# Graph convolution with a pair-routed feed-forward: tiles of 128 rows instead of 256

## The diff under test

- Tiles and rests have 128 rows instead of 256. The table gives 128 tiles and 28 rests, 156 jobs; it begins with the fourth step (5 tiles) instead of the eighth, and gives 8 tiles per step from then on. The first tile is set into phase 23 (as the job two ahead of it; its layer 1 in phase 25), two tiles into each phase from phase 27 on. After the phases come 69 jobs instead of 64.
- Layer 1 is one f32 matmul per half of an expert everywhere. The split of its operands into two fp32r parts, for jobs after the phases, is gone, with the second copy of W1 in SBUF and in the table of weights. A weight load is 289 KB; before it was 289 KB for tiles in phases and 417 KB after them.
- Both halves of both experts of a tile lie in one PSUM bank, and two tiles take turns with the banks. GELUs raise one semaphore per tile, not one per expert.
- SyncE reads the three numbers of a tile in one group of loads, and the rows and weights of a tile are requested together. Rows of 24 tiles, weights of 8 and outputs of 16 fit (before 14, 5 and 11 of 256 rows).
- VectorE's router work of a step (`choose`, then `rows` and `assign`) lies in three phases instead of two (`weigh`, `choose`, `rows` and `assign`), so row numbers and the table come one phase later; the statistics of the inputs move to other phases.

```diff
-    Q = 2 * P
-    CAP = NTOK + Q
+    CAP = NTOK + P
...
-    NB = 5
-    NX = 14
-    NO = 11
-    SOON = 5
+    NB = 8
+    NX = 24
+    NO = 16
+    RING = 8
+    SOON = 4
     PADS = 4
     LEAD = 16
-    BEGIN = 10
-    AHEAD = 2
+    BEGIN = 11
...
-
-    FULL = NTOK // Q
+        return max(0, -(-(n - L * (P - 1)) // P))
...
     upto = {s: full_tiles(T * P * (s + 1)) for s in range(FIRST, S - 1)}
-    upto[S - 1] = FULL
+    upto[S - 1] = NTOK // P
...
 
-    FULLS, RESTS = "full", "rest"
-    jobs = [(FULLS, d) for d in range(upto[S - 2])]
-    late = [(FULLS, d) for d in full_of(S - 1)]
-    rests = [(RESTS, l) for l in range(L)]
-    jobs += rests[:2]
-    for n in range(len(late)):
-        jobs.append(late[n])
-        lo, hi = [2 + (L - 2) * m // len(late) for m in (n, n + 1)]
-        jobs += rests[lo:hi]
+    FULL, REST = "full", "rest"
+    jobs = [(FULL, d) for d in range(EARLY)]
+    late = upto[S - 1] - EARLY
+    for l in range(0, L, PADS):
+        jobs += [(FULL, EARLY + d) for d in range(late * l // L, late * (l + PADS) // L)]
+        jobs += [(REST, l + i) for i in range(PADS)]
...
+    slots = {k: [] for k in range(KP + 5)}
     for s in range(FIRST, S - 1):
         todo = [d - 2 for d in full_of(s)]
         first = N * s + BEGIN
         for i in range(N):
-            slots[min(first + i, KP + 3)] += todo[len(todo) * i // N:len(todo) * (i + 1) // N]
-    LAST = slots.pop(KP + 3) + list(range(upto[S - 2] - 2, J + 2))
+            slots[min(first + i, KP + 4)] += todo[len(todo) * i // N:len(todo) * (i + 1) // N]
+    LAST = slots.pop(KP + 4) + list(range(EARLY - 2, J + 2))
...
+            def fetch_full(d):
+
+                j = jobs.index((FULL, d))
                 s = step_of(d)
-                q = d - full_of(s)[0]
+                q, n = d - full_of(s)[0], s - FIRST
+                if q == 0:
+                    sp.wait_ge(given_ready, n + 1)
+                    for p in range(max(0, s - NR + 1), s + 1):
+                        sp.wait_ge(rows_sent[p % NR], 16 * T * (p // NR + 1))
                 if d == 0:
-                    sp.wait_ge(w_stored, 80)
-                k = d % NB
+                    sp.wait_ge(pad_stored, 16)
+                    sp.wait_ge(w_stored, 64)
+                r, lo, hi = numbers(given[q:q + 1, n, 0:3], PADROW)
+                fetch_rows(j, r)
                 if d >= NB:
-                    sp.wait_ge(y_ps, job_of[FULLS, d - NB] + 1)
-                for i in range(2):
-                    e = sp.value_load(full_job[q:q + 1, s - FIRST, 1 + i:2 + i], min_val=0, max_val=E - 1)
-                    cols = slice(B1, WT) if unsplit(j) else slice(0, W1C)
-                    sp.dma_start(wj_f[:, k, i, cols], w_table[bass.ds(e, 1), :, cols].rearrange("o p w -> p (o w)")) \
-                        .then_inc(wj_loaded[k], 16)
+                    sp.wait_ge(y_ps, jobs.index((FULL, d - NB)) + 1)
+                for i, e in enumerate((lo, hi)):
...
-            for k in range(KP + 3):
-                s = (k - 6) // N
-                if k % N == 2 and s >= 0:
-                    scatter(s, range(SOON if k < KP else T))
+            for k in range(KP + 4):
+                s = (k - 7) // N
+                if k % N == 0 and s >= 0:
+                    scatter(s, range(SOON))
                 if k % N == 0 and k >= N:
                     norm_pow(k // N - 1)
-                    if k >= 2 * N:
-                        scatter(k // N - 2, range(SOON, T))
+                    if s >= 0:
+                        scatter(s, range(SOON, T))
                 if k % N == 1 and k >= N and k // N + 1 < S:
                     degree_pow(k // N + 1)
-                for _ in range([0, 3, 1, 1][k % N]):
-                    if phase_of.get(sent + 2, KP + 3) < k:
+                for _ in range([0, 2, 3, 3][k % N]):
+                    if phase_of.get(sent + 2, KP + 4) < k:
                         send_out(sent)
                         sent += 1
+            scatter(S - 1, range(T))
             for j in range(sent, J):
                 send_out(j)
...
             def gelus(j):
+                act.wait_ge(hid_ps, j + 1)
+                if is_given(j):
+                    act.wait_ge(wj_loaded[place_of(j)], 32 * (jobs[j][1] // NB + 1))
+                else:
+                    act.wait_ge(b1_ready, 1)
+                if j >= 2:
+                    act.wait_ge(y_ps, j - 1)
                 for i in range(2):
-                    act.wait_ge(hid_ps, 2 * j + i + 1)
-                    if i == 0:
-                        if is_full(j):
-                            d = jobs[j][1]
-                            act.wait_ge(wj_loaded[d % NB], 32 * (d // NB + 1))
-                        else:
-                            act.wait_ge(b1_ready, 1)
-                        if j >= 2:
-                            act.wait_ge(y_ps, j - 1)
                     for c in range(C):
-                        nc.scalar.activation(h[:, j % 2, i, c], H[i][:, c * Q:(c + 1) * Q], ACT.Gelu,
-                                             bias=b1_of(j, i, c)).then_inc(gelu_done, 1)
+                        n = C * i + c
+                        last = nc.scalar.activation(h[:, j % 2, i, c, :], H[j % 2][:, n * P:(n + 1) * P], ACT.Gelu, bias=b1_of(j, i, c))
+                last.then_inc(gelu_done, 1)
 
...
-            def choose(s):
+            def weigh(s):
...
-            for k in range(KP + 3):
+            for k in range(KP + 4):
                 early, late = slots[k][:1], slots[k][1:]
                 if k < KP:
                     add_bias(k)
                 for j in early:
-                    close_job(j - 2)
-                    scale_job(j + 2)
+                    job_slot(j)
                 if 0 <= k - 1 < KP:
                     residual(k - 1)
                 if k + 1 < KP:
                     evacuate_aT(k + 1)
-                for j in early:
-                    tail_of(j + 1)
+                for j in late:
+                    job_slot(j)
                 if k < 2:
                     stats(1, k)
                     if k == 1:
                 if k % N == 0 and k >= N and k // N + 1 < S:
                     scale_inputs(k // N + 1)
                 if k % N == 1 and k >= 5:
-                    choose((k - 5) // N)
+                    weigh((k - 5) // N)
                 if k % N == 2 and k >= 6:
-                    s = (k - 6) // N
+                    choose((k - 6) // N)
+                if k % N == 3 and k >= 7:
+                    s = (k - 7) // N
                     rows(s)
                     if FIRST <= s:
-                        assign(s)
-                if k % N >= 2 and k // N + 2 < S:
+                        assign(s - FIRST, len(full_of(s)))
+                if k % N < 2 and k >= N and k // N + 2 < S:
+                    stats(k // N + 2, k % N)
+                if k % N >= 2 and k < N and k // N + 2 < S:
                     stats(k // N + 2, k % N - 2)
-                for j in late:
-                    job_slot(j)
                 if k == 2:
...
                     split_b2()
-                    for n in range(4):
-                        dve.wait_ge(w1_hi_ready, n + 1)
-                        bank = [X, H[0], H[1], Y][n]
-                        nc.vector.tensor_tensor(w1_sb[:, 2 * n:2 * n + 2, C * P:2 * C * P],
-                                                bank[:, :].rearrange("p (e n) -> p e n", e=2),
-                                                w1_sb[:, 2 * n:2 * n + 2, 0:C * P].bitcast(F32), ALU.subtract) \
-                            .then_inc(w1_lo_ready, 1)
...
             def layer1(j):
-                pe.wait_ge(x_hi_ready, j + 1)
-                if not unsplit(j):
-                    pe.wait_ge(x_lo_ready, j - upto[S - 2] + 1)
-                if is_full(j):
-                    d = jobs[j][1]
-                    pe.wait_ge(wj_loaded[d % NB], 32 * (d // NB + 1))
+                pe.wait_ge(xjT_ready, j + 1)
+                if is_given(j):
+                    pe.wait_ge(wj_loaded[place_of(j)], 32 * (jobs[j][1] // NB + 1))
+                if j >= 2:
+                    pe.wait_ge(gelu_done, j - 1)
                 for i in range(2):
-                    if j >= 1:
-                        pe.wait_ge(gelu_done, 2 * C * (j - 1) + C * (i + 1))
                     for c in range(C):
-                        bank = H[i][:, c * Q:(c + 1) * Q]
-                        if unsplit(j):
-                            last = nc.tensor.matmul(bank, w1_of(j, i, 0, c), x_f[:, j % 2], start=True, stop=True)
-                            continue
-                        nc.tensor.matmul(bank, w1_of(j, i, 0, c), x_hi[:, j % 2], start=True, stop=False)
-                        nc.tensor.matmul(bank, w1_of(j, i, 0, c), x_lo[:, j % 2], start=False, stop=False)
-                        last = nc.tensor.matmul(bank, w1_of(j, i, 1, c), x_hi[:, j % 2], start=False, stop=True)
-                    last.then_inc(hid_ps, 1)
...
```

(169 more changed lines are left out.)

149 lines of the change are left out of this document (52 added, 97 removed).

## The program it belongs to

```python
def _L0_gnn_ref(x, adjacency_matrix, W, b, alpha):
    deg = adjacency_matrix.sum(axis=-1)
    deg = jnp.where(deg != 0, deg, 1.0)
    d_inv_sqrt = deg ** (-0.5)
    norm_adj = d_inv_sqrt[:, :, None] * adjacency_matrix * d_inv_sqrt[:, None, :]
    a_plus = norm_adj + jnp.maximum(alpha[0], 1e-10) * jnp.eye(N)
    h = jnp.einsum('bnm,bmf->bnf', a_plus, x)
    return jnp.einsum('bnf,pf->bnp', h, W) + b

def _L0_ffn_ref(x, gamma, beta, Wr, br, W1, b1, W2, b2):   # E = 8 experts, K = 2, D = 128, H = 256
    xn = (x - mu) * jax.lax.rsqrt(var + EPS) * gamma + beta
    logits = jnp.einsum('bsd,de->bse', xn, Wr) + br
    top_vals, top_idx = jax.lax.top_k(logits, K)
    w = jax.nn.softmax(top_vals, axis=-1)
    w_full = jnp.einsum('bsk,bske->bse', w, jax.nn.one_hot(top_idx, E))
    for e in range(E):
        h = jax.nn.gelu(jnp.einsum('bsd,dh->bsh', xn, W1[e]) + b1[e], approximate=False)
        y_e = jnp.einsum('bsh,hd->bsd', h, W2[e]) + b2[e]
        y = y + y_e * w_full[..., e, None]
    return y

x = x + _L0_gnn_ref(_layernorm(x), adj, ...)     # x, adj: 128 graphs x 128 x 128, fp32
x = x + _L0_ffn_ref(_layernorm(x), ...)
```

## Baseline

| what | before |
|---|---|
| time, median of 3 runs (lowest to highest) | 624.82 us (622.32 to 626.94) |
| profiled execution: time, span | 624.19 us, 622.5 us |
| granted TensorE clock, mean | 0.915 of full speed |
| busy: TensorE matmul, weight load | 521.4 us, 481.5 us |
| busy: VectorE, ScalarE, GpSimd | 394.9 us, 353.6 us, 389.4 us |
| DMA | 105.43 MB, mean 169 GB/s |
| jobs: tiles of full lists, rests | 64, 28, each of 256 rows |

### Its profile

The page is one execution under the profiler, slowest core; times in us unless marked ns, Lnnn a source line. Parts: engine busy times, 40 slices in busy tenths (PEclk is TensorE's granted clock), DMA queues, the critical chain, the costliest instruction groups (busy, mean ns, idle before and its releaser), DMA issues. The chain is left out here.

```text
span 622.5 us, 14852 instructions
## 1 busy us (share of the span) xinstructions
PE 521.4 (84%) x3746; PEld 481.5 (77%) x3746; DVE 394.9 (63%) x1895; ACT 353.6 (57%) x1319; POOL 389.4 (63%) x407
## 2 busy tenths in 40 slices
PE   6686666656658898988989869999999999999992
PEld 5655555555547787877879758999999999999992
DVE  3578788888868677688776662455455545554551
ACT  2577666676537466586756533555555555555550
POOL 0606888888746376878877767655555555555553
PEclk8678787887668999999899899999999999999997
DMA  8709933443159547574463657878876776755100
GB/s 227 199 32 297 154 109 107 126 123 111 58 146 278 176 138 203 159 216 137 140 198 110 203 143 236 244 248 266 266 237 212 222 230 189 217 168 176 51 7 15
DMA packets 87340, 105.43 MB, mean 169 GB/s; under 512 B 13528, under 2 KB 65150, under 8 KB 87256
## 3 DMA queue, kind: packets, MB, share of 16 engines
q1 hardware_dynamic: 49056, 73.08, 40.6%
q0 software_dynamic: 9984, 17.61, 8.5%
q10 hardware_dynamic: 28216, 13.79, 8.5%
HBM read 78.22 MB, written 29.86 MB: 174 GB/s over the span
## 5 line engine op out<-in xcount | busy, mean ns | idle before, releaser
L446 POOL DMA_INDIRECT out_dram<-o,xj x184 | 181.7, 988 | 120.0 <-DVE o L896 78.3
L439 POOL DMA_INDIRECT pair_lists<-x1e,row_no x128 | 125.8, 983 | 66.0 <-DVE row_no L812 32.0
L891 DVE SCALAR_TENSOR_TENSOR o_part<-Y,xj 128x128 f32<-128x128 f32 x184 | 56.0, 346 | 131.9 <-PE Y L1121 131.7
L1121 PEld LDWEIGHTS Y<-wj,h 128*128 128x128 f32 x1024 | 129.0, 198 | 4.6
L1121 PE MATMUL Y<-wj,h 128*128 128x128 f32 x1024 | 129.2, 281 | 0.0
L614 ACT ACTIVATE h<-H,wj 128x256 f32<-128x256 f32 x256 | 100.9, 474 | 13.7 <-PE H L1093 10.3
L579 ACT ACTIVATE squares<-x1e 128x128 f32<-128x128 f32 x128 | 50.3, 396 | 98.3 <-DVE x1e L745 68.6
L1045 PE MATMUL UB<-V,xT 128*128 128x146 f32 x256 | 55.6, 348 | 24.3 <-ACT xT L544 23.7
L1045 PEld LDWEIGHTS UB<-V,xT 128*128 128x128 f32 x256 | 43.1, 228 | 34.5 <-ACT xT L544 32.7
L622 ACT ACTIVATE x_hi<-X 128x256 fp32r<-128x256 f32 x59 | 22.7, 385 | 82.4 <-PE X L1105 81.1
L1089 PE MATMUL H<-x_f,wj 128*128 128x256 f32 x264 | 63.5, 384 | 0.9 <-ACT h L614 0.9
(11 more groups left out here) (166 smaller groups left out, 1089.5 us busy)
## 6 DMA issues: line engine op xcount, KB each, us to landing
wj<-w_table SPq DMA_DIRECT2D x62, 417.0 KB
wj<-w_table SPq DMA_DIRECT2D x66, 289.0 KB
xj<-pair_lists SPq DMA_DIRECT2D x92, 140.0 KB, 3.0
xt<-in_x_dram ACTq DMA_DIRECT2D x26, 256.0 KB, 4.8
at<-in_adj_dram ACTq DMA_DIRECT2D x26, 256.0 KB, 5.0
pair_lists<-pad_rows SPq DMA_DIRECT2D x29, 140.0 KB, 3.1
out_dram<-o,xj POOLq DMA_INDIRECT x184
w_table<-w_sb SPq DMA_DIRECT2D x1, 2048.0 KB, 8.3
```

What stands on the lines that cost most here:

```text
L439: nc.gpsimd.indirect_dma_start(out=lists[:, :], out_offset=bass.IndirectOffsetOnAxis(ap=row_no[:, p, t:t + 1], axis=0), in_=x1e[:, p, t, : ...
L446: nc.gpsimd.indirect_dma_start(out=out_rows, out_offset=bass.IndirectOffsetOnAxis(ap=xj[:, j % NX, i, TOK:TOK + 1].bitcast(U32), axis=0), ...
L891: last = nc.vector.scalar_tensor_tensor(o_part[:, i, :], Y[:, 2 * P * i:2 * P * i + P], xj[:, m, i, GLO:GLO + 1], xj[:, m, i, 0:P], ALU.mu ...
L1121: last = nc.tensor.matmul(y[:, t, i, :], h[:, j % 2, i, c, t * P:(t + 1) * P], w2_of(j, i, c), start=False, stop=(i == 1 and t == 1 and c ...
```

## Timing with the edit

The edit cost 3.0% of the run time.

The changed kernel took 644.85 us (641.93 to 646.55, four runs) beside 624.95 us for the kernel before: a ratio of 1.0302, 95% interval 1.0272 to 1.0331. It is 3% slower, where 570 us were forecast. The profiled execution has a span of 644.8 us beside 622.5 us.

What follows compares the result with a forecast made beforehand. Weight traffic was taken to set the phases with tiles and TensorE alone the tiles after them: 391 + 25 + 145 + 12 = 573 us, stated as 570 us with a simpler start giving a few back; range 546 to 604 us.

Steps and rivals of the forecast that it cites:

- last projection of the graphs: Phases while graphs arrive: tiles begin at 125 us, then 38 phases of 7.0 us, so the last phase at 391 us.
- from there to the first job after the phases: Between the last phase of the graphs and the remaining tiles: 25 us for the emptying phases.
- the jobs after the phases: After the phases: 69 remaining 128-row tiles at 2.1 us of TensorE each, 145 us against about 235 us before.
- from the last job's transposes to the end: End of the kernel, after the tiles: 12 us.
- From about 372 us on TensorE alone is full: Kernel before, after graphs arrive: TensorE the only full engine, 341 matmul records in 40 us, 3.65 us per 256-row tile.
- Tiles from phase 25 on at 7.0 us per phase: Phases with tiles: begin at phase 25 instead of 40, at 125 us, and each of 38 phases takes 7.0 us.
- 1.8 MB per phase: Phases with tiles: doubled weights bring traffic to 1.18 + 0.59 = 1.8 MB, 6.9 us at 258 GB/s.
- 6.6 us: Kernel before, phases with one 256-row tile: (342.6 - 190.9) / 23 = 6.6 us each, against 4.37 us without tiles.
- mostly hidden: VectorE's router work in three phases makes the last rows one phase later, at little visible cost.
- The way to a slower end that the forecast named: Weight loads and ScalarE's short GELUs hold both regimes: phases 8.0 us, tiles 2.4 us, 632 us; slower overall given 0.04.

## Review

### Why the prediction was wrong

The forecast was 570 us, faster, and 644.85 us were measured, slower. The main cause is SyncE, the engine that issues the loads of rows and weights. Before it can issue the loads of a tile it reads the tile's row and expert numbers from a table and compares them with bounds. A full tile takes it 3.12 us, nearly what it took before, but a tile has half the rows and TensorE is done with it in 2.09 us. Leaving out only the comparisons, instructions that move no data, took the changed kernel from 644.85 us to 586.82 us, 6.1% below the kernel before, while the same edit in the kernel before changed nothing to speak of (ratio 0.9979).

The terms of the forecast against the trace, in us (the first job after the phases is that whose transposes come 68 jobs before the last; in the last column the kernel without comparisons; the forecast's 145 us are for 69 jobs, the measured ones for the 68 distances between them):

| term | forecast | changed kernel | without comparisons |
|---|---|---|---|
| last projection of the graphs | 391 | 397.0 | 384.5 |
| from there to the first job after the phases | 25 | 39.8 | 32.8 |
| the jobs after the phases | 145 | 188.4 | 147.1 |
| from the last job's transposes to the end | 12 | 19.7 | 19.6 |
| sum | 573 | 644.8 | 584.0 |

- **"From about 372 us on TensorE alone is full", and therefore 69 x 2.1 = 145 us.** This is the step that failed. It was true of the kernel before, though from about 390 us on (from 380 to 390 us TensorE was busy for 8.7 of 10 us), and it was carried over to a kernel in which TensorE's time per tile falls from 3.66 to 2.09 us, without asking which engine comes next. Measured were 188.4 / 68 = 2.77 us per job. With the comparisons gone the jobs took 147.1 / 68 = 2.16 us, and with the expert numbers as constants, which leaves one number of three to load, 2.20 us, so TensorE's price of a tile, 18 records, was right. The 43 us that the step missed are the largest of the 72 us between 573 and 644.8 us.
- **SyncE was in no term.** The profile's busy times leave out register work and the issuing of DMAs, so its table has no row for SyncE; only the timeline of its queue shows it. There the kernel before has 3.4 us from one full tile's weights to the next one's. After the change five full tiles and four rests make a batch, so that row would have given 5 x 3.4 = 17 us for the full tiles alone, against 18.8 us of TensorE for all nine; the four rests, with the four pads that end other lists, took another 23.3 - 5 x 3.12 = 7.7 us in the changed kernel, which makes 24.7 us.
- **The three numbers of a tile in one group of loads, a part of the change, got no price.** It gains: with three single loads the kernel took 652.18 us. But it only took the tile from some 3.4 to 3.12 us on SyncE, where halving the rows asked for about 2 us.
- **The phases.** Tiles from phase 25 on at 7.0 us per phase were forecast, and 391 us for the last projection; from projection to projection 7.02 us were measured, and 397.0 us for the last. Most of the difference lies in the first 25 phases: the projection of phase 25 came at 129.7 us instead of 125 us (120.2 us in the kernel before; this was not followed up). That 7.0 us was met is mostly luck, since its reason doesn't hold. The forecast let 1.8 MB per phase set it, but with the traffic of 180 to 340 us cut from 260 to 168 GB/s by smaller weight loads a phase still took (392.3 - 128.1) / 38 = 6.95 us. Without the comparisons it took (384.1 - 126.6) / 38 = 6.78 us, so SyncE, with eight tiles of 3.1 us or more (25 us) in the 28 us of a step, was part of the pitch there too. What remains is what the kernel before takes from projection to projection with tiles in its phases, (342.25 - 185.65) / 23 = 6.81 us; the forecast read 6.6 us there, because it counted from a layer 1 to a projection. What sets these 6.8 us no run took apart.
- **The emptying phases and the end.** 25 us were set down and 39.8 us measured; 7 of these 15 us go with the comparisons, the rest was not taken apart; the forecast called the phase by which the last rows come later "mostly hidden", and no run tested that. From the last job's transposes to the end are 19.6 and 19.7 us in the table and 622.5 - 601.8 = 20.7 us in the kernel before, so the 12 us of end were too small, also with the last job's 2.1 us taken off (17.6 us).
- **The way to a slower end that the forecast named**, weight bytes and short GELUs with tiles of 2.4 us, is not what happened. Of the 20 us by which the kernel became slower, bytes could give back 10 us (634.60 us with 44% of the weight bytes per tile), and it stayed slower than before. GELUs of 368 ns, four to a tile, left TensorE at 2.16 us per job as soon as SyncE was quick enough.
- **TensorE's clock** was granted at 0.91 instead of 1.00 after the phases. It fell after each wait for rows (0.57 from 503 to 506 us, right after one) and was whole, 1.00, from 480 to 560 us in the kernel without comparisons. So it follows from the waits. TensorE still waited at the next batch, so its slow matmuls probably used time that it would have spent waiting; no run shows this by itself.

### What to carry to other kernels

When a change makes the work items smaller, write down for every engine, the one that only issues DMAs included, what one item costs it that doesn't shrink; the new limit is the engine with the largest of these, and it may have no row in a table of busy times. Read the issuing queue's timeline and take the distance between two equal issues. An address that is known only at run time is not free: load the numbers in groups (three in one group saved some 0.3 us per tile here), leave out comparisons where the tables can't hold a wrong value, and keep the issue per item under the time in which the item is computed.

### What the runs showed of the hardware

- Between two issues on SyncE, one number loaded from SBUF took 0.77 us with its two comparisons (kernel before) and 0.48 us without them (the same kernel without comparisons). The three numbers of a tile in one group took 1.74 us with comparisons and about 0.96 us without them in the changed kernel, four numbers in one group 1.58 us and 0.51 us. So a comparison cost 0.13 to 0.15 us each time.
- Without comparisons a group of four numbers took hardly longer than one number (0.51 against 0.48 us), and the three of a tile took twice that; the price didn't follow the count, and what makes up the 0.96 us no run took apart. The Trainium skill ("DMA: Bandwidth & Descriptors", section "Latency and other measured facts") gives a floor of about 600 ns for a `tensor_load`; if that is the instruction behind these numbers, the 0.48 us here are below it. The Trainium skill also says ("Runtime: NRT & Kernel Launch", section "Instruction fetch mechanics") that loading registers, there from HBM, costs about 200 ns per register even in bulk; the four numbers from SBUF here, at 0.51 us in all, cost less.
- The issue of the DMA for a tile's rows held SyncE for 0.33 us, and the pair of weight loads took 0.85 us with the gap between them, whether a load moved 289 KB or 128 KB. With the experts as constants the pair took 0.90 us and the gap ahead of it 0.05 us instead of 0.20 us, so the register in the address by itself made little difference; the loads and comparisons of the numbers did.
